# Bias matmuls of an attention and feed-forward kernel: from full-array matmuls to row tiles

## What was changed

The biases get slots of 32 rows each: the three terms of first-layer bias k lie in rows 32k to 32k+2 of side 0 of `b_rows`, those of the projection in rows 0 to 2 and those of the second product in rows 32 to 34 of side 1. A bias matmul of either product then contracts over the 32 rows of its slot, at the row tile of the array that starts there, with a matrix of ones as weights. The four of the first product are issued together before `hidden`, and the one of the second product right behind them (in the pass of tile 2, and in the two passes after the last tile, by itself; in the pass of tile 1 the four go in two pairs). Each group waits for its banks before the first of it is issued. The projection's bias keeps a full-array matmul. One DMA into `b_rows` becomes six, and GpSimd builds `ones` and a smaller `pick`.

```diff
-        pick = sb("pick", [P, BS, P], BF16)
-        b_rows = sb("b_rows", [P, D], BF16)
+        ones = sb("ones", [P, P], BF16)
+        pick = sb("pick", [P, P], BF16)
+        b_rows = sb("b_rows", [P, 2, D], BF16)
...
-                sp.dma_start(b_rows[0:3 * BS, :], b_scratch.rearrange("t (s n) -> (t s) n", n=D)).then_inc(b_rows_ready, 16)
+                slots = [(k, 0, B_FC + k) for k in range(F // D)] + [(0, 1, B_PROJ), (1, 1, B_OUT)]
+                for i, side, k in slots:
+                    sp.dma_start(b_rows[i * HD:i * HD + 3, side, :], b_scratch[:, k * D:(k + 1) * D]).then_inc(b_rows_ready, 16)
...
-            split_b()
-            place_pick()
+            nc.gpsimd.memset(ones[:], 1.0).then_inc(ones_ready, 1)
+            nc.gpsimd.memset(pick[:], 0.0).then_inc(pick_zeroed, 1)
+            pool.wait_ge(pick_zeroed, 1)
+            nc.gpsimd.memset(pick[0:3, :], 1.0).then_inc(ones_ready, 1)
+            split_b()
...
+            def start_bias(dst, i, side):
+
+                rows = slice(i * HD, (i + 1) * HD)
+                nc.tensor.matmul(dst, ones[rows, :], b_rows[rows, side, :], start=True, stop=False,
+                                 tile_position=(i * HD, 0))
...
-                nc.tensor.matmul(bank[PJ_BANK], pick[:, B_PROJ, :], b_rows[:], start=True, stop=False)
+                nc.tensor.matmul(bank[PJ_BANK], pick[:], b_rows[:, 1, :], start=True, stop=False)
...
+            def start_hidden(t, ks=range(4)):
+
+                at_least(pe, gelu_ready, 4 * t)
+                for k in ks:
+                    start_bias(bank[k], k, 0)
+
+            def start_second(t):
+                at_least(pe, y_ready, t - 1)
+                start_bias(bank[D_BANKS[t % 2]], 1, 1)
+
             def hidden(t, k):
-                at_least(pe, gelu_ready, 4 * (t - 1) + k + 1)
-                nc.tensor.matmul(bank[k], pick[:, B_FC + k, :], b_rows[:], start=True, stop=False)
...
             def second_product(t, hf):
-                if hf == 0:
-                    at_least(pe, y_ready, t - 1)
-                    nc.tensor.matmul(bank[D_BANKS[t % 2]], pick[:, B_OUT, :], b_rows[:], start=True, stop=False)
...
+                    start_hidden(0)
                     hidden(0, 0)
...
+                    start_hidden(t, range(2) if t == 1 else range(4))
+                if t > 2:
+                    start_second(t - 2)
+                if t < TILES:
                     hidden(t, 0)
                     hidden(t, 1)
...
+                        start_hidden(t, range(2, 4))
                     hidden(t, 2)
                     hidden(t, 3)
...
+                if t == 2:
+                    start_second(0)
                 if t >= 2:
                     second_product(t - 2, 0)
```

More of the change, by code:

```diff
@@ L179, in xattn_ffn @@
         b_hi_ready, b_rest_ready, b_mid_ready = sem("b_hi_ready"), sem("b_rest_ready"), sem("b_mid_ready")
-        pick_steps = sem("pick_steps")
+        ones_ready, pick_zeroed = sem("ones_ready"), sem("pick_zeroed")
         b_lo_ready, b_stored, b_rows_ready = sem("b_lo_ready"), sem("b_stored"), sem("b_rows_ready")
@@ L340, in quantize_weights @@
                 nc.gpsimd.tensor_tensor(by_block(hq[:, c % 2, :], NB), w, magic, ALU.subtract).then_inc(wchunk_q, 1)
[L342 to L349, removed]
             def split_b():
@@ L1091, in _ @@
                     pe.wait_ge(wp_lo_ready, 1)
-                    pe.wait_ge(b_rows_ready, 16)
-                    pe.wait_ge(pick_steps, 4)
+                    pe.wait_ge(b_rows_ready, 6 * 16)
+                    pe.wait_ge(ones_ready, 2)
                     project_upper(t - 1)
```

## The computation

```python
def lowprec_linear(x, w, b, m_bits, bk):
    xq = block_quant(x, m_bits, bk)          # blocks of 32 share an exponent, 3 bits of mantissa
    wq = block_quant(w, m_bits, bk)
    return jnp.einsum('bsk,nk->bsn', xq, wq) + b
# attention (16 heads, 77 keys): softmax(q k' + attn_bias) v @ proj_w.T + proj_b
x = x + attention(_layernorm(x), ctx, ctx, attn_bias, ..., proj_b)
h = lowprec_linear(_layernorm(x), w_fc, b_fc, 3, 32)      # 512 -> 2048
h = jax.nn.gelu(h, approximate=False)
x = x + lowprec_linear(h, w_proj, b_proj, 3, 32)          # 2048 -> 512
```

## Baseline

| what | value |
|---|---|
| time, three runs | 213.7, 214.51, 238.69 us; median 214.51 |
| profiled execution: its own time, span of its slowest core | 214.81 us, 213.2 us |
| spans of the eight cores | 208.7 to 213.2 us |
| TensorE busy | 196.5 us (92%) |
| VectorE, GpSimd, ScalarE busy | 158.9 us (75%), 154.3 us (72%), 123.2 us (58%) |
| share of TensorE in the chain that ended last | 61% |
| first-layer bias matmuls (line 984) in the trace | 32, mean 379 ns |
| `hidden` matmuls (line 986) in the trace | 127, mean 379 ns |

### Profiler output for the unedited kernel

One profiled execution on the slowest core, in us unless ns is written; L12 is line 12 of the kernel. 1 busy time (PEld: TensorE's weight loads), 2 busy tenths in 40 slices (PEclk: granted clock), 3 DMA queues, 4 the chain that ended last, 5 costly groups with the idle time before them and its releaser, 6 DMA issues.

```text
span 213.2 us, 4365 instructions; the slowest of 8 cores (208.7 to 213.2 us)
## 1 busy us (share of the span) xinstructions
PE 196.5 (92%) x1257; PEld 143.7 (67%) x1272; DVE 158.9 (75%) x248; ACT 123.2 (58%) x274; POOL 154.3 (72%) x141
## 2 busy tenths in 40 slices
PE   5479999988899999999999989999999999999884
PEld 5369867877678986989898848665454545545441
DVE  2599267798843949889798967979998897754841
ACT  0062523799818727788998968637454845347430
POOL 2398304797926768979897918596999999979550
PEclk9855599999999999999999999999999999999999
DMA  6999997137227071654600000000010101101021
GB/s 132 262 311 331 299 302 224 26 123 228 87 59 259 2 274 46 225 198 157 250 3 2 2 3 0 0 0 3 2 51 3 51 0 52 49 0 49 0 93 60
DMA packets 10048, 22.47 MB, mean 105 GB/s; under 512 B 1718, under 2 KB 2858, under 8 KB 9514
## 3 DMA queue, kind: packets, MB, share of 16 engines
q1 hardware_dynamic: 9834, 22.11, 32.1%
q0 software_dynamic: 192, 0.08, 0.2%
HBM read 19.91 MB, written 2.12 MB: 103 GB/s over the span
## 4 chain that ended last, share of the span: by engine, by line
PE 61%; POOL 9%; DVE 9%; issue 8%; DMA 6%; ACT 4%; SPq 1%; DVEq 0%; ACTq 0%; POOLq 0%
PE psum L986 13%; PE psum L1005 11%; POOL hid L337 3%; POOL hq L340 3%; PE psum L984 3%; PE psum L1021 3%; PE psum L933 3%; PE psum L995 3%; DMA hid<-w_proj 3%; PE psum L887 3%; PE psum L890 3%; PE psum L894 3%; DMA x_all<-x 3%; PE psum L922 2%; ACT prob L453 2%
## 5 line engine op out<-in xcount | busy, mean ns | idle before, releaser
L337 POOL TENSOR_TENSOR hid<-hid,hmag 128x2048 f32<-128x2048 f32 x8 | 29.2, 3651 | 15.0 <-DVE hmag L687 15.0
L453 ACT ACTIVATE prob<-prob,nmx 128x77 f32<-128x77 f32 x128 | 34.6, 351 | 2.1 <-DVE nmx L647 2.1
L986 PE MATMUL psum<-wfc_t,xn 128*128 128x512 bf16 x127 | 32.6, 379 | 0.1
L505 ACT COPY prob<-psum 128x1024 bf16<-128x1024 bf16 x16 | 16.1, 1013 | 24.4 <-PE psum L995 24.4
L340 POOL TENSOR_TENSOR hq<-hid,hmag 128x2048 bf16<-128x2048 f32 x8 | 29.2, 3649 | 1.1
L1005 PE MATMUL psum<-wpj_t,prob 128*128 128x512 bf16 x126 | 29.0, 379 | 0.4
L421 POOL TENSOR_TENSOR hq<-hid,hmag 128x512 bf16<-128x512 f32 x24 | 27.0, 1152 | 2.1 <-DVE hid L740 2.1
L677 DVE TENSOR_REDUCE ham<-hid 128x32 f32<-128x1024 f32 x16 | 19.1, 1211 | 3.7 <-DMA hid<-w_proj 3.7
L986 PEld LDWEIGHTS psum<-wfc_t,xn 128*128 128x128 bf16 x128 | 12.5, 98 | 13.8
L1005 PEld LDWEIGHTS psum<-wpj_t,prob 128*128 128x128 bf16 x128 | 12.2, 98 | 14.0 <-issue 1.3
L933 PE MATMUL psum<-pairs 124*128 124x66 f32 (+1 forms) x160 | 20.7, 272 | 0.9 <-DVE xn_lo L615 0.8
(11 more groups left out here) (113 smaller groups left out, 451.5 us busy)
## 6 DMA issues: line engine op xcount, KB each, us to landing
bias_in<-bias SPq DMA_DIRECT2D x8, 616.0 KB, 7.7
hid<-w_fc SPq DMA_DIRECT2D x4, 1024.0 KB, 11.4
hid<-w_proj SPq DMA_DIRECT2D x4, 1024.0 KB, 6.0
x_all<-x SPq DMA_DIRECT2D x8, 256.0 KB, 7.7
out<-x_all SPq DMA_DIRECT2D x8, 256.0 KB, 2.0
wfc_t<-wk SPq DMA_DIRECT2D x1, 1024.0 KB, 8.0
wpj_t<-wq SPq DMA_DIRECT2D x2, 512.0 KB, 10.1
wfc_t<-wv SPq DMA_DIRECT2D x1, 1024.0 KB, 12.5
```

The lines of the kernel that those rows point to most:

```text
L337: nc.gpsimd.tensor_tensor(w, w, magic, ALU.add).then_inc(wchunk_sum, 1)
L453: last = nc.scalar.activation(part, part, ACT.Exp, bias=nmx[:, t % 2, h:h + 1])
L505: nc.scalar.copy(hq_t[:, t % 2, hf * (FC // 2):(hf + 1) * (FC // 2), :].rearrange("p a b -> p (a b)"), bank[T4_BANK + hf].bitcast(BF16)).t ...
L986: last = nc.tensor.matmul(bank[k], xq_t[:, t % 2, c, :], wfc_t[:, c, k * D:(k + 1) * D], start=False, stop=c == DC - 1)
```

## A guess before measuring

TensorE was taken to bound the second stage, GpSimd close behind. Savings of 1.6 us in five passes and 0.32 us each in tiles 0 and 2, less losses, sum to about 1.4 us; from about 214.1 us, 212.6 us forecast, within 210.6 to 214.8.

## Measured

The edit saved 0.73% of the run time.

| | before | after |
|---|---|---|
| median | 214.38 us (8 runs) | 212.86 us (8 runs) |
| ratio, 95% interval | | 0.9927 [0.9912, 0.9943] |
| profiled execution, span of its slowest core | 214.81 us, 213.2 us | 212.66 us, 211.1 us |
| from the start of the first first-layer bias to the start of the last addition to the output, here called the stretch | 85.8 us | 84.3 us |

(Now and then an execution of either kernel takes 235 us or more; the ratio leaves these out.)

A forecast was written before the change was run, and what follows sets the result against it.

The forecast's parts named there:

- its own sum of 1.4 us: Whole kernel: savings in five passes and tiles 0 and 2, less losses of tile 1 and lone biases, about 1.4 us.
- The five passes with all five small biases: Second stage: five biases take 0.43 us plus changeover instead of 1.08 us, saving 0.32 us per pass, 1.6 us in all.
- tile 0: Its group of four first-layer biases saves 0.864 - 0.54 = 0.32 us.
- The pass of tile 2: Its group of four biases saves 0.32 us; its lone bias loses up to 0.32 us.
- the pairs of tile 1: Tile 1, four first-layer biases issued as two pairs: each pair loses 0.1 us.
- the tail behind the last `hidden`: End of the kernel: lone biases there lose up to 0.32 us each.
- The cost of changing between full array and row tiles: TensorE around each row-tile group: the overlap of 0.16 us is lost on the way in and on the way out.
- the new wait for all four banks: Ahead of a pass's biases: costs nothing, as the last gelu ends 0.9 us before the pass begins.
- the lone biases: Pass of tile 2 and tail, single biases on a row tile: each loses up to 0.32 us.
- The bound by GpSimd: Second stage: GpSimd's 8.91 us would hold back part of some 5 us without tiling changes, leaving 3 to 4 us.
- the row tiles might not overlap: Each bias group costs its old time plus 0.32 us, about eleven times: 217.6 us; no chance of its own given.

## Review

### Why the prediction was right, and where its sum was not

Predicted were 212.6 us, and 212.86 us were measured (ratio 0.9927; 214.38 us before the change). The prediction started from 214.1 us, and its own sum of 1.4 us would have led to 212.7 us. The main cause is the one that was named: in the second stage TensorE bounds the kernel, and four first-layer bias matmuls that each took a slot of 0.216 us (the distance from one full matmul to the next) now run at once: the pass of TensorE, that is its work for one tile, fell from 9.11 to 8.89 us. With all the small bias matmuls in one row tile, so that they can't run at once, a pass took 9.54 us, and the kernel took 1.4% longer than before the change instead of 0.7% less.

But that the sum, 1.4 us, came so near to the 1.5 us measured was luck, since its errors cancelled. The five passes with all five small biases (tiles 3 to 7) were to give 1.6 us and gave 1.2 us, and tile 0 was to give 0.32 us and gave 0.01 us: 0.7 us less. The pass of tile 2 (predicted 0, measured 0.22 us), the pairs of tile 1 (-0.2 us against 0) and the tail behind the last `hidden` (about -0.3 us, as far as the sum shows it, against 0.07 us) came out 0.8 us better.

- **The cost of changing between full array and row tiles was set too high.** The prediction took a full pipeline overlap of 0.16 us on the way in and again on the way out, 0.32 us. The traces show 0.09 us ahead of the first row tile and 0.10 us behind the last (the group of five takes 0.54 us, two slots are 0.43 us; a group of four takes 0.33 us, one slot is 0.22 us). The Trainium skill (TensorEngine Tiling (Array Packing), Tiling Modes) says that such a change drains the engine; the trace agrees that there is a cost, of about 0.2 us for both ways together. This made the group of five worth 0.45 us a pass, not 0.32 us.
- **A wait was missed.** The prediction looked at the new wait for all four banks, which indeed costs nothing (the last gelu ends at 169.37 us, 0.97 us ahead of the biases at 170.34 us in the changed kernel), and not at the place that the second product's bias left. That matmul stood between transposes and product, and its 0.22 us covered the end of ScalarE's copy of the transposed hidden rows, for which the second half of the product waits. The trace of before had it to see:

```profile
177.81 1.02 ACT L505 COPY prob<-psum 128x1024 bf16<-128x1024 bf16 x1
```

The copy ended at 178.83 us, and the second half started at 177.23 + 8 x 0.216 = 178.96 us, 0.13 us later. In the changed kernel, where the half does wait for the copy, it follows 0.14 us after it. There was no slack. So moving the matmul gave nothing at the new place, where it is the fifth and takes a slot of its own, and cost a wait of 0.22 us at the old one. Two runs bear this out: the same order with all biases over the full array makes a pass 0.22 us longer than before (9.33 us; the kernel took 215.51 us, 0.5% more than before), and with this one bias put back and the four left on row tiles the pass falls to 8.68 us and the kernel takes 211.49 us, 1.5% faster than before. A pass thus gained 0.22 us where 0.32 us were predicted.
- **Tile 0 was to give 0.32 us and gave 0.01 us.** TensorE was through with its `hidden` 0.5 us earlier, and waited for ScalarE's copies in the attention's products right after: the 16 products took 2.42 us instead of 2.01 us. This part isn't bound by TensorE alone, which its busy share did not tell. The last 0.1 us went into the change to row tiles for tile 1's first pair.
- **The pairs of tile 1 and the lone biases.** The pairs cost nothing where a loss of 0.2 us was predicted (a pair takes 0.1 us on the way in and 0.32 us to the next full matmul, and two slots are 0.43 us). The lone one in the pass of tile 2 cost 0.2 us more than its slot, while the four there gained 0.43 us: 0.22 us together, where the prediction had 0. Two lone ones stand in the tail; the first lies ahead of a wait for GpSimd (1.58 us), and only the last is on the path, with about 0.4 us instead of 0.2 us. But the tail did not grow (15.46 against 15.53 us): before the change TensorE spent 0.29 us more than its slots between the last two groups of transposes of hidden rows (203.26 to 205.72 us, for 2.17 us of slots), a wait for GpSimd. Its last operation ended at 205.47 us, 0.25 us ahead of the last transposes, and those at 203.26 us had followed GpSimd by 0.24 us. The longer bias takes the place of this wait: in the changed kernel GpSimd ends at 203.47 us and the transposes follow only at 203.84 us.
- **The bound by GpSimd was set too high.** The prediction read its 8.91 us of busy time in one pass of before as what it needs, and said that it would hold back part of a larger gain. It limited nothing here, and 8.91 us is not the limit: with the one bias put back the pass was 8.68 us, and GpSimd's work for a tile took 8.49 us without gaps. The window of 9.10 us had held more than one tile's work, since GpSimd ran faster than the passes there. At 8.68 us the 8.49 us are nearly reached.
- **That the row tiles might not overlap** was the way to the other side, with 217.6 us, a ratio of 1.015 to the median before. They do overlap. With the overlap taken away by laying all small biases in one row tile the ratio was 1.0141, near to that by other terms: 0.2 us instead of 0.32 us for each change of tiling, and the missed wait.

### What to carry to other kernels

In this kernel matmuls over 32 rows, laid in different row tiles and issued together, cost one slot (0.216 us) plus some 0.2 us for going into the tiling and out of it: four gained 0.43 us, two nothing, and one alone lost 0.2 us. A fifth that shared a row tile cost its full slot. Before a matmul is moved, look at what it covers where it stands: if the next one starts just as its producer's result arrives, moving it turns its time into a wait, and it is better left in place (with the second product's bias put back alone the kernel took 211.49 us instead of 212.86 us).

### What the runs showed of the hardware

- A matmul of 512 columns on a row tile shows about the same length as a full one (371 to 385 ns against 376 to 379 ns), and five in one row tile take 1.18 us, five slots of 0.216 us and 0.10 us for the way out.
- The way out costs the same after one, two, four or five of them. Two of them in the changed kernel, four biases at 144.57 us and one at 148.69 us:

```profile
144.57 0.40 PE L945 MATMUL psum<-b_rows,ones 32*128 32x512 bf16 x4
144.90 3.63 PE L997 MATMUL psum<-wfc_t,xn 128*128 128x512 bf16 x16
148.37 0.39 PE L981 MATMUL psum<-ident_bf,xn 128*128 128x128 bf16 x4
148.69 0.38 PE L945 MATMUL psum<-b_rows,ones 32*128 32x512 bf16 x1
149.00 3.63 PE L1013 MATMUL psum<-wpj_t,prob 128*128 128x512 bf16 x16
```

The next full matmul starts 0.33 us after four, 0.32 us after two and 0.31 us after one: a slot of 0.216 us and some 0.1 us. After five, of which two share a row tile, it starts 0.54 us later, two slots and 0.1 us. The four transposes before the single one take 0.32 us to it, where they take 0.22 us ahead of a full matmul: 0.1 us for the way in.
